# The last pair of blocks of a four-layer graph kernel, finished block by block

### Which function is being tuned?

```python
h = jnp.maximum(_layernorm(x, axis=-1), 0.0)
x = x + _L0_gnn_ref(h, adj, ...)      # grouped convolution over the first 25 nodes
h = jnp.maximum(_layernorm(x, axis=-1), 0.0)
x = x + _L1_gnn_ref(h, adj, ...)      # sum over neighbours, two-layer MLP
h = jnp.maximum(_layernorm(x, axis=-1), 0.0)
x = x + _L2_gnn_ref(h, adj, ...)      # Laplacian, softplus
h = jnp.maximum(_layernorm(x, axis=-1), 0.0)
x = x + _L3_gnn_ref(h, adj, ...)      # the layer that the change touches

def _L3_gnn_ref(node_features, adj_matrix, W, b):     # (8, 1024, 128), (8, 1024, 1024)
    degree = jnp.sum(adj_matrix, axis=-1)
    d_inv_sqrt = jnp.power(degree, -0.5)
    d_inv_sqrt = jnp.where(jnp.isinf(d_inv_sqrt), 0.0, d_inv_sqrt)
    norm_adj = adj_matrix * d_inv_sqrt[:, :, None] * d_inv_sqrt[:, None, :]
    transformed = jnp.einsum('bnf,of->bno', node_features, W) + b
    output = jnp.einsum('bnm,bmo->bno', norm_adj, transformed)
    return jax.nn.relu(output)
```

### Which lines change?

For the last pair alone (blocks 6 and 7), five steps go block by block. ScalarE makes two copies of 128 columns, each with its own signal. TensorE waits for each and signals after each block's products; block 6's product goes to the bank turn as before, block 7's to the bank mlp, which nothing uses at that time. VectorE does scaling, maximum of block 6, then scaling, maximum of block 7, where it did two scalings and one maximum of 256 columns. SyncE stores the two blocks by two transfers of 64 KB in place of one of 128 KB. Pairs 0 to 2 are as they were.

```diff
--- before.py
+++ after.py
@@ -216,11 +216,15 @@
             sp_.dma_start(weights[:, :], t_in["weights"]).then_inc(w_in, 16)
             sp_.dma_start(gb_row[:, :], t_in["rows"][HID + D:HID + 3 * D].partition_broadcast(1)).then_inc(l2_in, 16)
             sp_.dma_start(rows[:, HID + D:], t_in["rows"][HID + 3 * D:].partition_broadcast(P)).then_inc(l3_in, 16)
-            for q in range(NQ):
+            for q in range(NQ - 1):
                 sp_.wait_ge(x3_done, q + 1)
                 sp_.dma_start(out[q * PAIR:(q + 1) * PAIR, :].rearrange("(k p) d -> p k d", p=P),
                               by_block(two(o, q))).then_inc(stored, 16)
-            sp_.wait_ge(stored, 16 * NQ)
+            for i in range(2):
+                k = NB - 2 + i
+                sp_.wait_ge(x3_done, NQ + i)
+                sp_.dma_start(out[k * P:(k + 1) * P, :], blk(o, k)).then_inc(stored, 16)
+            sp_.wait_ge(stored, 16 * (NQ + 1))
 
         @block.tensor
         def _(pe):
@@ -413,10 +417,15 @@
                     last.then_inc(a3_mm, 1)
 
             def output_weights(q):
-                pe.wait_ge(oT_copied, q + 1)
                 for i in range(2):
-                    last = mm(blk(out_bank[q], i), blk(oT, 2 * q + i), w3, start=True, stop=True)
-                last.then_inc(o_mm, 1)
+                    if q == NQ - 1:
+                        pe.wait_ge(oT_copied, q + 1 + i)
+                    elif i == 0:
+                        pe.wait_ge(oT_copied, q + 1)
+                    dst = blk(mlp, 0) if q == NQ - 1 and i else blk(out_bank[q], i)
+                    last = mm(dst, blk(oT, 2 * q + i), w3, start=True, stop=True)
+                    if q == NQ - 1 or i:
+                        last.then_inc(o_mm, 1)
 
             at_b2 = sum(FIELDS[s] for s in ("x", "adj", "eye", "pairs", "member", "fusion"))
             at_sel = at_b2 + FIELDS["b2"]
@@ -579,7 +588,11 @@
 
             def oT_copy(q):
                 act.wait_ge(a3_mm, max(q, 1))
-                a(two(oT, q), sum3[q], ACT.Copy).then_inc(oT_copied, 1)
+                if q == NQ - 1:
+                    for i in range(2):
+                        a(blk(oT, 2 * q + i), blk(sum3[q], i), ACT.Copy).then_inc(oT_copied, 1)
+                else:
+                    a(two(oT, q), sum3[q], ACT.Copy).then_inc(oT_copied, 1)
 
             nc.scalar.preload_act_table_set("natural_log_exp_and_others")
             act.wait_ge(l0_fmax, 1)
@@ -1030,9 +1043,17 @@
             norm3(3)
             v3_low(2)
             v3_low(3)
-            for q in range(NQ):
+            for q in range(NQ - 1):
                 output_scale(q)
                 output(q)
+            dve.wait_ge(resid_done, NQ)
+            for i in range(2):
+                k = NB - 2 + i
+                dve.wait_ge(o_mm, NQ + i)
+                v.scalar_tensor_tensor(blk(o, k), blk((out_bank[NQ - 1], mlp)[i], 0), s_in[:, k:k + 1], blk(resid, k),
+                                       ALU.mult, ALU.add).then_inc(o_done, 1)
+                dve.wait_ge(o_done, NQ + i)
+                v.tensor_tensor(blk(o, k), blk(o, k), blk(x2, k), ALU.max).then_inc(x3_done, 1)
 
         @block.gpsimd
         def _(pool):
```

### Where does the old version spend its time?

One profiled execution on the slowest core, in us unless ns is written; L12 is line 12 of the kernel. 1 busy time (PEld: TensorE's weight loads), 2 busy tenths in 40 slices (PEclk: granted clock), 3 DMA queues, 4 the chain that ended last, 5 costly groups with the idle time before them and its releaser, 6 DMA issues.

```text
span 103.9 us, 1556 instructions; the slowest of 8 cores (100.6 to 103.9 us)
## 1 busy us (share of the span) xinstructions
PE 91.8 (88%) x473; PEld 70.4 (68%) x473; DVE 74.0 (71%) x255; ACT 51.6 (50%) x120; POOL 32.1 (31%) x54
## 2 busy tenths in 40 slices
PE   4999999999999987999399599999999889869950
PEld 3684569875885534679198298888889558748930
DVE  5472370717697989996999998888616969944491
ACT  3434006999000951660715857676556896570310
POOL 0052021000005000796662344422300389388000
PEclk9999955559999999999999999999999999999996
DMA  2999999999600000000000000000000000000033
GB/s 69 161 247 294 321 357 340 323 326 224 163 29 0 0 0 0 0 0 0 3 0 0 0 6 0 3 0 0 0 6 0 0 0 0 0 0 9 0 101 101
DMA packets 4384, 8.01 MB, mean 77 GB/s; under 512 B 373, under 2 KB 2678, under 8 KB 4376
## 3 DMA queue, kind: packets, MB, share of 16 engines
q1 hardware_dynamic: 4230, 7.84, 25.8%
q10 hardware_dynamic: 146, 0.07, 0.3%
HBM read 7.38 MB, written 0.52 MB: 76 GB/s over the span
## 4 chain that ended last, share of the span: by engine, by line
PE 57%; DVE 24%; issue 8%; ACT 5%; POOL 3%; DVEq 0%; ACTq 0%
PE turn L231 7%; PE acc L238 6%; PE acc L235 5%; PE acc L236 5%; PE mlp L354 5%; PE acc L245 4%; PE hid L293 4%; DVE rowsum L697 3%; PE turn L303 3%; DVE adjL L686 3%; POOL rs L1042 3%; PE acc L260 2%; DVE u L888 2%; PE acc L335 2%; PE turn L344 2%
## 5 line engine op out<-in xcount | busy, mean ns | idle before, releaser
L235 PE MATMUL acc<-adjH,v2H 128*128 128x512 f32 (+1 forms) x46 | 17.5, 380 | 2.2 <-ACT v2H L577 1.8
L238 PE MATMUL acc<-adjH,v2L 128*128 128x512 f32 (+1 forms) x46 | 16.7, 362 | 0.8 <-DVE v2L L875 0.8
L1042 POOL TENSOR_TENSOR rs<-ve,power 128x2 f32<-128x2 f32 (+3 forms) x7 | 6.5, 931 | 32.4 <-DVE ve L711 22.7
L236 PE MATMUL acc<-adjL,v2H 128*128 128x512 f32 (+1 forms) x46 | 16.2, 353 | 0.0
L532 ACT ACTIVATE h<-x,sh,rs 128x128 f32<-128x128 f32 x8 | 3.4, 483 | 17.2 <-DVE sh L718 17.2
L235 PEld LDWEIGHTS acc<-adjH,v2H 128*128 128x128 f32 x46 | 8.7, 189 | 4.1 <-ACT v2H L577 2.2
L231 PE MATMUL turn<-still 128*128 128x512 f32 x25 | 10.1, 562 | 1.5 <-DVE still L726 1.5
L238 PEld LDWEIGHTS acc<-adjH,v2L 128*128 128x128 f32 x46 | 8.6, 188 | 3.3 <-DVE v2L L875 1.2
L354 PE MATMUL mlp<-weights,sT 128*128 128x128 f32 x64 | 8.8, 281 | 1.7 <-DVE x L915 1.7
L354 PEld LDWEIGHTS mlp<-weights,sT 128*128 128x128 f32 x64 | 7.8, 191 | 3.5 <-issue 2.1
L245 PE MATMUL acc<-raw,h 128*128 128x512 f32 x20 | 10.0, 634 | 0.0
(11 more groups left out here) (187 smaller groups left out, 197.7 us busy)
## 6 DMA issues: line engine op xcount, KB each, us to landing
raw<-in_adjT SPq DMA_DIRECT2D x8, 512.0 KB, 12.6
w<-in_w SPq DMA_DIRECT2D x2, 640.0 KB, 9.7
out<-w SPq DMA_DIRECT2D x4, 128.0 KB, 1.8
weights<-in_weights SPq DMA_DIRECT2D x1, 448.0 KB, 16.5
rows<-in_rows SPq DMA_DIRECT2D x1, 320.0 KB, 13.7
x<-in_x SPq DMA_DIRECT2D x1, 256.0 KB, 10.8
w<-in_L_gnn_W SPq DMA_DIRECT2D x1, 256.0 KB
x<-in_x SPq DMA_DIRECT2D x1, 192.0 KB, 3.5
```

The source lines that it names most:

```text
L235: mm(dst, sH, mH, start=start, stop=False)
L236: mm(dst, sH, mL, start=False, stop=False)
L238: return mm(dst, sL, mH, start=False, stop=stop)
L1042: return gp.tensor_tensor(dst, src, power[0:dst.shape[0], 0:n], ALU.pow)
```

### How fast was the old version?

| what | before |
|---|---|
| time, median of 3 runs | 105.5 us (105.5 to 105.68) |
| the profiled execution: its time | 105.76 us |
| its span, on the slowest core (core 6) | 103.9 us |
| spans of all cores | 100.6 to 103.9 us |
| PE busy | 91.8 us (88%) |
| DVE busy | 74.0 us (71%) |
| ACT busy | 51.6 us (50%) |
| POOL busy | 32.1 us (31%) |
| the four output stores | 128 KB each, issued by SyncE from 98.5 to 101.7 us, 0.38 us for one issue, 1.8 us from issue to landing |
| one scaling of 128 columns (L996) | 339 to 351 ns |
| the pair's copy on ScalarE (L582) | 381 to 384 ns |

### What was predicted before the run?

The prediction took the last pair's serial tail (copy, products, VectorE, last store) as the bound. It summed 0.02 us from VectorE and 0.2 us from the transfer, 0.2 to 0.25 of 105.5 us, to 105.27 us, range 105.0 to 105.65 us.

### What happened to the run time?

Run time stayed within half a per cent, down by 0.25%.

The changed kernel takes 105.37 us (median of 17 runs) against 105.64 us for the kernel before (17 runs): a ratio of 0.9975, 95% interval 0.9963 to 0.9986. That is 0.27 us less by the medians, a small but real gain.

What follows compares the result with a forecast made beforehand.

Steps and rivals of the forecast that it cites:

- a VectorE that ends where it did: Last pair on VectorE: earlier start and added block-wise work nearly cancel, ending about 101.61 us against 101.63; 0.02 us won.
- VectorE becomes free about 0.34 us after it starts the maximum of pair 2, and wins at most 0.2 us there: VectorE before the last pair: free from about 100.37 us, scaling started at 100.57 us; at most 0.2 us won.
- Scaling and maximum by block cost VectorE most of it again, about 1.25 us in place of 1.06 us: VectorE's last pair: two scalings, two 128-column maxima and handoffs take about 1.25 us, against 1.06 us before.
- The halved data of the last store is the gain that is left, about 0.2 us; the fixed parts before and after it stay: Last output store: 64 KB takes half of the 0.41 us data time, fixed parts stay; 0.2 us won.
- The store of block 6 doesn't delay that of block 7: Output stores: block 6's is issued some 0.6 us ahead, more than one issue of 0.38 us, so no delay.
- The way to the other side: Maximum of block 6 not overlapped, handoffs dearer, 0.3 us in all; smaller store gains nothing: 105.75 us; slower had chance 0.10.

### Why was the prediction right, and which term was too small?

The forecast was 105.27 us, 0.23 us below the kernel before by the times known then, from a VectorE that ends where it did and a last transfer that takes half as long. The change measured 105.37 us against 105.64 us, 0.27 us less. The main cause is the smaller last store. Its tail, from the end of VectorE's last instruction to the end of the span, fell from 2.28 to 1.98 us, 0.30 us, on the mean of the 8 cores, while VectorE ended 2.24 us after the last pair's first copy on ScalarE began, against 2.25 us before. Two runs show that this is the cause. The changed kernel with one 128 KB store in place of two of 64 KB has a tail of 2.31 us and took 1.0001 times the time of the kernel before (0.9981 to 1.0020). The kernel before with nothing changed but a last store of 64 KB (block 6 left out) has a tail of 2.01 us and took 0.9970 times as long (0.9951 to 0.9988).

Point by point:

- *VectorE becomes free about 0.34 us after it starts the maximum of pair 2, and wins at most 0.2 us there.* Right. In the changed kernel that maximum starts at 99.98 us and the next scaling at 100.33 us, although block 6's product was done at 99.67 + 0.49 = 100.16 us. With the copies and products by block, but VectorE's two scalings and one maximum and the one 128 KB store as before, VectorE ended 0.21 us sooner, and the kernel took 0.9982 times as long (0.9959 to 1.0006; the time alone can't tell it from 1, the traces of all 8 cores do).
- *Scaling and maximum by block cost VectorE most of it again, about 1.25 us in place of 1.06 us.* Right, 1.25 us. The rows that make the sum, on core 2 of the changed kernel:

```profile
100.33 0.34 DVE L1053 SCALAR_TENSOR_TENSOR w<-turn,sc,xnT 128x128 f32<-128x128 f32 x1
100.71 0.29 DVE L1056 TENSOR_TENSOR w<-w,x 128x128 f32<-128x128 f32 x1
100.92 0.34 DVE L1053 SCALAR_TENSOR_TENSOR w<-mlp,sc,xnT 128x128 f32<-128x128 f32 x1
...
101.29 0.29 DVE L1056 TENSOR_TENSOR w<-w,x 128x128 f32<-128x128 f32 x1
```

  A maximum waits for its own scaling, so each of the two pairs has one full latency and a handoff of 0.03 to 0.04 us, and only the second scaling overlaps the maximum ahead of it (starts 0.21 us after it, 0.08 us before its end). The second scaling thus starts 0.59 us after the first, where it was 0.27 us, and the last maximum takes 0.29 us in place of 0.42 us: 0.32 us more and 0.13 us less. With the block-wise VectorE and stores but one copy and one product signal, the ratio was 1.0000 (0.9988 to 1.0011): this half takes with one hand what it gives with the other, 0.20 us more on VectorE and 0.07 us by the order of two waits against 0.29 us less behind it.
- *The halved data of the last store is the gain that is left, about 0.2 us; the fixed parts before and after it stay.* The mechanism was right, and the data's term too: its share of the DMA engines' time went from 0.45 to 0.23 us, and from the first packet's start to the last one's end it took 0.39 in place of 0.62 us. What was sized too small is the tail as a whole, 0.30 us, since the parts held for fixed shrank too. The first packet came 0.82 us after the start of SyncE's issue in place of 0.86 us, with an issue of 0.34 us in place of 0.37 us; in the kernel before with a last store of 64 KB it came after 0.82 us as well. From the last packet to the landing it took 0.35 in place of 0.38 us, a difference within the spread of the cores. Why a smaller store has its first packet sooner wasn't examined beyond the shorter issue. The Trainium skill, page "DMA: Bandwidth & Descriptors", section "Anatomy of one DMA — SWDGE (gpsimd) path", splits a transfer issued by gpsimd into a fixed part of about 2 us and a part by bytes at 436 GB/s; for 64 KB less that is an estimate of 0.15 us. The stores here are issued by SyncE, and their data moved at about 290 GB/s, 0.23 us for 64 KB, with 0.30 us less over the whole tail; the measurement decides.
- *The store of block 6 doesn't delay that of block 7.* Right: the two were issued from 101.02 to 101.95 us, 0.34 us each, and the first issue was over (101.36 us) 0.22 us before VectorE had finished block 7 (101.58 us). The second's first packet came 0.82 us after its issue's start, as in the kernel in which nothing is sent ahead of block 7.
- *The way to the other side* was 0.3 us of VectorE's cost and a store that gains nothing by its size, 105.75 us. VectorE's extra work was 0.19 us in the change, and the store gained 0.30 us. Its sum was also too high by the forecast's own terms: 0.3 us of cost less the 0.2 us that VectorE starts earlier is 0.1 us, 105.6 us.

The parts also add up, by the traces (means of the 8 cores). Copies and products by block alone shorten the stretch from the last pair's copy to the end of the span by 0.21 us; VectorE and stores by block alone, with the waits in the order of the kernel before, by 0.11 us (one execution); the whole change by 0.31 us. So each half gives by itself what it gives in the whole, and the two add: the block-wise products pay for the block-wise VectorE, and that is what allows the small store with the whole output stored. In the changed kernel the two uses of 0.2 us cancel, and the store's 0.3 us are what the time shows.

The second PSUM bank belongs to the first half. With both blocks' products in one bank and the first scaling waiting for both products, VectorE ended 0.17 us later and the gain went from 0.25% to 0.14% (ratio 0.9986, 0.9972 to 1.0000). The Trainium skill, page "PSUM — Partial Sum Buffer", section "PSUM bank collisions raise a hardware error", says that two engines may not use one bank in the same partitions at once, even at different addresses, and that nothing stalls them. No run here shows such a collision; the runs show the price of the wait that avoids it without a second bank.

### What carries over to other kernels?

Follow the last output back from its landing: what is behind the last compute instruction (here 2.3 us) has a part that goes with the bytes of the last store alone, and 64 KB less there gave 0.27 us with no compute touched. Splitting the last tile to get that has a price on the engine in front of it (here 0.20 us on VectorE, where the second scaling has to follow the first maximum). Here the block-wise VectorE and stores without the early products left at most 0.1 us of the gain; the whole came because VectorE could also start 0.2 us earlier. When the expected gain is a few tenths of a microsecond, measure from an event just ahead of the change on every core; the spans of the cores differ by ten times the effect.

### What did the runs show that was not expected?

The order of two waits in front of an instruction costs time even where one of them is long satisfied. The residual was ready from about 95.5 us on (with one copy and one product signal, VectorE and stores by block, GpSimd's last addition for it ran from 94.75 to 95.48 us on core 5), nearly 5 us before the products' end at 100.32 us. In that kernel, with the wait for the residual first and the wait for the products last, the first scaling started 0.11 us after the products' end (1.26 against 1.15 us after the copy's start); with the products' wait first and the satisfied one last, 0.04 us, and VectorE ended 0.07 us sooner, on the mean of the 8 cores. The change has the slower order. By its trace that costs nothing there, though no run of it has the other order: block 6's product ends at 100.16 us, 0.11 us later is 100.27 us, and VectorE is free only 0.34 us after it starts the maximum of pair 2 at 99.98 us, at 100.32 us. What in the engine makes the difference wasn't examined.
